# Parts of q and k stored by chunk, and loaded for two batches at a time

**Profile.** The page is one execution under the profiler, slowest core; times in us unless marked ns, Lnnn a source line. Parts: engine busy times, 40 slices in busy tenths (PEclk is TensorE's granted clock), DMA queues, the critical chain, the costliest instruction groups (busy, mean ns, idle before and its releaser), DMA issues.

```text
span 746.7 us, 8821 instructions
## 1 busy us (share of the span) xinstructions
PE 494.4 (66%) x2392; PEld 280.6 (38%) x2392; DVE 489.8 (66%) x753; ACT 295.9 (40%) x538; POOL 379.9 (51%) x329
## 2 busy tenths in 40 slices
PE   4975567777776966550399915438988866039990
PEld 2422232332332422250288702214444435028880
DVE  3984799898998998598033339457887728402333
ACT  2775444434334433030144313116777753004430
POOL 5263699999999997056235535300000005533552
PEclk9995878897887888855599959559999985559996
DMA  8904146435335433204256224982333000525634
GB/s 230 263 12 88 28 99 112 99 106 128 101 99 128 99 101 68 99 4 174 57 159 205 80 82 118 185 212 38 52 48 42 2 2 1 174 60 142 198 99 133
DMA packets 68147, 77.02 MB, mean 103 GB/s; under 512 B 7680, under 2 KB 50624, under 8 KB 67856
## 3 DMA queue, kind: packets, MB, share of 16 engines
q1 hardware_dynamic: 65168, 70.55, 38.1%
q0 software_dynamic: 2944, 6.05, 2.3%
HBM read 58.81 MB, written 17.64 MB: 102 GB/s over the span
## 4 chain that ended last, share of the span: by engine, by line
PE 32%; DVE 17%; POOL 15%; DMA 14%; issue 10%; SPq 7%; ACT 4%; POOLq 1%; DVEq 0%; ACTq 0%
DMA scr<-bc_rows 9%; PE pb L1448 8%; PE pb L1456 6%; POOL modrow L525 4%; DVE xn L888 4%; POOL xs L562 4%; PE pb L1551 4%; PE pb L1537 3%; POOL scr L525 3%; DVE big L911 3%; PE pb L1357 2%; POOL xn L516 2%; POOL scr L516 2%; DMA qk_parts<-scr 1%; DVE stats L876 1%
## 5 line engine op out<-in xcount | busy, mean ns | idle before, releaser
L747 ACT ACTIVATE pb<-big,aneg 128x510 f32 x128 | 83.0, 680 | 122.2 <-DVE hT L952 66.2
L771 ACT ACTIVATE scr<-pb,big 128x256 f32<-128x256 f32 x120 | 50.1, 471 | 122.7 <-PE pb L1448 122.2
L575 POOL DMA_INDIRECT yt<-big,rowid x60 | 57.5, 959 | 75.9 <-DVE big L1114 65.6
L1211 DVE TENSOR_REDUCE mx<-pb 128x4 f32<-128x1024 f32 x64 | 77.1, 1217 | 26.0 <-PE pb L1520 25.2
L525 POOL TENSOR_TENSOR scr<-big,scr 128x1024 f32<-128x1024 f32 x32 | 75.7, 2375 | 24.4 <-DVE big L936 16.5
L839 ACT ACTIVATE scr<-pb 128x512 f32<-128x512 f32 x128 | 71.2, 592 | 35.5 <-PE pb L1537 34.1
L952 DVE TENSOR_TENSOR_SCAN hT<-pb,modrow 128x1024 f32<-128x1024 f32 x32 | 72.5, 2277 | 9.1 <-POOL modrow L525 9.1
L1380 PE MATMUL pb<-xn,ident 128*128 128x512 f32 x128 | 73.9, 720 | 4.9 <-POOL xn L516 4.9
L525 POOL TENSOR_TENSOR modrow<-big,scr 128x1024 f32<-128x1024 f32 x32 | 76.8, 2417 | 0.0
L952 DVE TENSOR_TENSOR_SCAN scr<-pb,scr 128x1024 f32<-128x1024 f32 x32 | 72.7, 2280 | 1.7 <-POOL scr L525 1.4
L1380 PE MATMUL pb<-scr,ident 128*128 128x512 f32 x128 | 66.8, 653 | 0.0
(11 more groups left out here) (200 smaller groups left out, 886.3 us busy)
## 6 DMA issues: line engine op xcount, KB each, us to landing
scr<-bc_rows SPq DMA_DIRECT2D x64, 256.0 KB, 4.9
big<-in_blob SPq DMA_DIRECT2D x30, 515.5 KB, 3.8
modrow<-bc_rows SPq DMA_DIRECT2D x24, 256.0 KB, 3.4
big<-qk_parts SPq DMA_DIRECT2D x32, 192.0 KB, 5.2
modrow<-mod_rows SPq DMA_DIRECT2D x2, 2048.0 KB, 7.1
xs<-big SPq DMA_DIRECT2D x4, 967.5 KB, 10.4
big<-xs SPq DMA_DIRECT2D x30, 129.0 KB, 2.3
qk_parts<-scr SPq DMA_DIRECT2D x8, 384.0 KB, 7.5
```

The costliest lines, as they stand in the source:

```text
L575: nc.gpsimd.indirect_dma_start(out=yt_d[k], out_offset=bass.IndirectOffsetOnAxis(ap=rowid[:, m, q:q + 1], axis=0), in_=ysb[m][:, q * D:(q ...
L747: nc.scalar.activation(dA[n % 2][:, h, :, 1:L], dlt[:, h, ts(c, CH)].rearrange("p (b l) -> p b l", b=2)[:, :, 1:L], ACT.Exp, scale=aneg[:, ...
L771: nc.scalar.activation(h1[m][:, f, :], pb[1 + f // 2][:, (f % 2) * ET:(f % 2 + 1) * ET], func, bias=blob[m][:, O_B1 + f:O_B1 + f + 1]).the ...
L1211: V.tensor_reduce(mx[:, half, :, place, :], pairs[n % 2][:, :, :].rearrange("p k (q l) -> p k q l", q=2), AX.X, ALU.max, negate=True).then ...
```

**Starting point.**

- median of 3 runs: 755.82 us (751.06 to 756.19)
- profiled execution: 748.48 us, span 746.7 us, clock 0.81
- PE busy: 494.4 us (66%)
- DVE busy: 489.8 us (66%)
- DMA packets: 68147, of them 7680 under 512 B, 50624 under 2 KB, 67856 under 8 KB
- loads of q and k parts: x32, 192.0 KB each, 5.2 us to landing
- stores of q and k parts: x8, 384.0 KB, 7.5 us to landing

**Task.**

```python
H, hd = 16, 8
def proj(W, b):
    return (jnp.einsum('bld,ed->ble', x, W) + b).reshape(B, L, H, hd)
q, k, v = proj(Wq, bq), proj(Wk, bk), proj(Wv, bv)
scores = jnp.einsum('bqhd,bkhd->bhqk', q, k) / math.sqrt(hd)
scores = scores + bias[None, :, None, :]          # -(slope of head) * key position
attn = jax.nn.softmax(scores, axis=-1)
out = jnp.einsum('bhqk,bkhd->bqhd', attn, v).reshape(B, L, D)
return jnp.einsum('bld,ed->ble', out, Wo) + bo
```

**Modification.** The parts in memory lie by chunk, then combination, then one run of 512 positions for each of the 128 dimensions and heads. The order of the dimensions and heads (`by_dim`) is changed so that the eight heads of one parity are neighbours, and one load reads 8 KB for each row. An operand buffer holds a chunk, two batches, with rows by head and 512 positions; there are two such buffers for q and two for k, in place of four each for one batch. A load waits until the two batches of its buffer are done. The rows of the maxima are no longer one run in the buffer, and each of their transfers is made in two.

```diff
-        qk_d = dram("qk_parts", (2, KR // HD, HD, H, T), bf16)
+        qk_d = dram("qk_parts", (2, NC, KR // HD, P, CH), bf16)
...
-        qA = [big[:, k * T // 2:(k + 1) * T // 2].bitcast(bf16).rearrange("p (h l) -> p h l", h=HP) for k in range(RING)]
-        kA = [big[:, k * T // 2:(k + 1) * T // 2].bitcast(bf16).rearrange("p (h l) -> p h l", h=HP) for k in range(RING, 2 * RING)]
+        qkA = [[big[:, (2 * k + i) * T:(2 * k + i + 1) * T].bitcast(bf16).rearrange("p (h l) -> p h l", h=HP) for i in (0, 1)] for k in (0, 1)]
+        qA, kA = [[qkA[k][m // 2][:, :, m % 2 * L:(m % 2 + 1) * L] for m in range(RING)] for k in (0, 1)]
...
-                            sp.dma_start(qk_d[qk, first:first + n, :, :, ts(c, CH)].rearrange("c d h t -> (d h) c t"),
-                                         parts[j][:, p0:p0 + 1, :].to_broadcast([P, n, CH])).then_inc(s(f"parts_out{j}"), 16)
+                    for first, n in ((0, 3), (3, 2), (5, 1)):
+                        p0 = (QPART, KPART)[qk][first]
+                        part = (parts[j][:, p0:p0 + 1, :].to_broadcast([P, n, CH]), parts[j][:, 0:n, :])[qk]
+                        sp.dma_start(qk_d[qk, c, first:first + n, :, :].rearrange("r p t -> p r t"), part).then_inc(s(f"parts_out{j}"), 16)
...
-            def load_qk(b):
-                m = b % RING
-                if b >= RING:
-                    sp.wait_ge(s("sT"), (b - RING + 1) * H)
-                for par in range(2):
-                    r = par * P // 2
-                    sp.dma_start(qA[m][r:r + KR, :, :], qk_d[0, :, :, par::2, b * L:(b + 1) * L].rearrange("c d h l -> (c d) h l")
-                                 ).then_inc(s(f"qk_in{m}"), 16)
-                    sp.dma_start(kA[m][r:r + KR, :, :], qk_d[1, :, :, par::2, b * L:(b + 1) * L].rearrange("c d h l -> (c d) h l")
-                                 ).then_inc(s(f"qk_in{m}"), 16)
+            def load_qk(c):
+                if c >= 2:
+                    sp.wait_ge(s("sT"), (2 * c - 2) * H)
+                for qk in range(2):
+                    rows = qk_d[qk, c, :, :, :].rearrange("r (d s h) t -> (r d) s (h t)", d=HD, s=2)
+                    for par in range(2):
+                        r = par * P // 2
+                        sp.dma_start(qkA[qk][c % 2][r:r + KR, :, :].rearrange("p h t -> p (h t)"), rows[:, par, :]
+                                     ).then_inc(s(f"qk_in{c % 2}"), 16)
...
-                        sp.dma_start(qA[m][row:row + 1, half * QUADS:(half + 1) * QUADS, :].rearrange("p h l -> p (h l)"),
-                                     mparts[par * 2 * QUADS:(par + 1) * 2 * QUADS, half, r, :]).then_inc(s(f"max_in{half}"), 16)
+                        for q in range(2):
+                            sp.dma_start(qA[m][row:row + 1, half * QUADS:(half + 1) * QUADS, q * P:(q + 1) * P],
+                                         mparts[par * 2 * QUADS + q:(par + 1) * 2 * QUADS:2, half, r, :]
+                                         ).then_inc(s(f"max_in{half}"), 16)
 
             parts_out(0)
             chunk_in(0)
             load_qk(0)
-            load_qk(1)
             parts_out(1)
             chunk_in(1)
-            load_qk(2)
-            load_qk(3)
+            load_qk(1)
             parts_out(2)
             parts_out(3)
             load_max(0, 0)
...
                 if b + 1 < B:
                     load_max(b + 1, 0)
                     load_max(b + 1, 1)
-                if b + RING < B:
-                    load_qk(b + RING)
+                if b % 2 and b // 2 + 2 < NC:
+                    load_qk(b // 2 + 2)
...
-                    act.wait_ge(s(f"max_in{half}"), 64 * (n // 2))
+                    act.wait_ge(s(f"max_in{half}"), 128 * (n // 2))
...
-                if j == 0:
-                    pe.wait_ge(s(f"qk_in{m}"), 64 * (b // RING + 1))
+                if j == 0 and b % 2 == 0:
+                    pe.wait_ge(s(f"qk_in{b // 2 % 2}"), 64 * (b // RING + 1))
...
-                    pe.wait_ge(s(f"max_in{h // (H // 2)}"), 64 * (b + 1))
+                    pe.wait_ge(s(f"max_in{h // (H // 2)}"), 128 * (b + 1))
...
-    by_dim = lambda w: w.reshape((H, HD) + w.shape[1:]).swapaxes(0, 1).reshape(w.shape)
+    by_dim = lambda w: np.moveaxis(w.reshape((HP, 2, HD) + w.shape[1:]), (0, 1, 2), (2, 1, 0)).reshape(w.shape)
```

More of the change, by code:

```diff
@@ L373, in parts_out @@
                     sp.wait_ge(s("parts"), 2 * c + qk + 1)
-                    if qk == 0:
-                        for first, n in ((0, 3), (3, 2), (5, 1)):
-                            p0 = QPART[first]
-                            sp.dma_start(qk_d[qk, first:first + n, :, :, ts(c, CH)].rearrange("c d h t -> (d h) c t"),
-                                         parts[j][:, p0:p0 + 1, :].to_broadcast([P, n, CH])).then_inc(s(f"parts_out{j}"), 16)
[L380 to L383, removed]
-            def load_qk(b):
-                m = b % RING
-                if b >= RING:
-                    sp.wait_ge(s("sT"), (b - RING + 1) * H)
-                for par in range(2):
-                    r = par * P // 2
-                    sp.dma_start(qA[m][r:r + KR, :, :], qk_d[0, :, :, par::2, b * L:(b + 1) * L].rearrange("c d h l -> (c d) h l")
-                                 ).then_inc(s(f"qk_in{m}"), 16)
-                    sp.dma_start(kA[m][r:r + KR, :, :], qk_d[1, :, :, par::2, b * L:(b + 1) * L].rearrange("c d h l -> (c d) h l")
-                                 ).then_inc(s(f"qk_in{m}"), 16)
+                    for first, n in ((0, 3), (3, 2), (5, 1)):
[11 more added lines that the diff above has]
+                                     ).then_inc(s(f"qk_in{c % 2}"), 16)
             def chunk_in(c):
```

**Outcome.** New time over old: 1.0328, so slower.

The changed kernel takes 776.41 us (775.98 to 780.11, 4 runs), the kernel before 753.97 us (751.06 to 756.19, 4 runs). The ratio is 1.0328, with a 95% interval of 1.0296 to 1.0360: slower by 3.3%. The span of the profiled execution is 774.2 us, against 746.7. The page: 56,371 DMA packets in place of 68,147, with the same 77.02 MB; the loads of q and k are x16 of 384.0 KB, 7.5 us from issue to landing (median); the stores of q and k, still x8 of 384.0 KB, take 9.8 us and not 7.5; the mean granted clock is 0.792.

What follows compares the result with a forecast made beforehand. The prediction took the kernel around the change to be bound by transfers and their issue. Its terms, -5 + 3 + 4 = +2 us against a median of 755.8 and a profiled 748.5, meant no change: 756 us, 80% range 747 to 765.

Steps and rivals of the forecast that it cites:

- The place of the late load: Steady attention: loads of pairs 2 and 3 issued about 5.6 us into a batch, first rows used 10.2 us in.
- The rate of 8 KB pieces: Loads of q and k: about twice the rate of 512-byte pieces, 5.3 us for 1.57 MB against some 10.6.
- a term put at 4: Later loads in attention: landing at about 12.4 us, use at 10.2, leaves near 2 us of waiting twice: +4 us.
- The start: Before the first exponentials: faster loads bring stores and maxima sooner, less the cost of more maxima issues; gain about 5 us.
- the second chunk's stores: Start of attention: chunk 1's stores, behind the loads, land 5.3 us sooner, and the maxima with them.
- The doubled transfers of maxima: Steady attention: eight issues instead of four, chain 8.3 us against 7.0; about 0.4 us stays, seven times: +3 us.
- the waits for VectorE behind them: Steady attention: a TensorE wait just behind the maxima takes up 1.0 of the 1.3 us their longer chain adds.

**Why the prediction was wrong.**

I forecast 756 us, no change, in a range of 747 to 765; the changed kernel took 776.4 us, 3.3% above the one before.

The main cause is the joint load of two batches in the later part of attention. It can be issued only when both batches of its buffer are done and the transfers of maxima ahead of it in the queue are out, and then 1.57 MB must land before the first row is used. TensorE stood still for 6.6 and 7.0 us, and ran at half clock for 9.5 and 8.9 us behind these waits. With the loads alone cut by batch again, and issued as each half of the buffer came free, the kernel took 753.5 us, as the one before (ratio 0.9997). With the joint loads at the same late moment but with an eighth of the data it took 753.5 us too (ratio 1.0019). So the loss needs both: the late moment and the 1.57 MB behind it.

**The place of the late load: right.** I forecast that the load would be issued 4.6 us before its first use. The trace has the issue at 536.4 and TensorE at the point of use at 541.2, 4.8 us later. I had also made this load the largest of the costs.

**The rate of 8 KB pieces: the step that failed.** I estimated that pieces of 8 KB run at twice the rate of 512-byte pieces, and so that the load would land 6.8 us after its issue and cost 2 us of waiting twice. It landed 11.4 and 12.0 us after its issue, and TensorE waited 6.6 and 7.0 us: 13.6 us for a term put at 4. Full engines moved about 177 GB/s in 8 KB pieces and 137 to 150 in 512-byte ones. The Trainium skill, page DMA: Bandwidth & Descriptors, section Specifications, puts the least transfer for line rate at 512 bytes or more. The two rates fit this in so far as longer pieces brought little. The estimate rested on no row for such pieces. It should have had a range down to no gain at all, and that would have given waits near 7 us.

**TensorE's clock: missing from the sum.** Behind both waits the granted clock was 0.50 (1.2 GHz) for 9.5 and 8.9 us, and 16 matmuls that take 1.07 us took 1.93. With 112 extra matmuls in the first wait, which left 0.18 us of standing still, the clock stayed at 1.00 and TensorE passed the same work in 6.8 us, not 10.2. So the wait of 6.6 us cost 3.4 us more. In that run 2.4 us of them reached the next wait's end, as the next load took 1.2 us longer to land, and its whole attention was no shorter (138.6 us against 138.8), with longer stretches at 0.50 at the start and the end. Behind its second wait, of 2.1 us, the clock fell as well. The Trainium skill, page TensorE: Matmul & The Clock Gate, section Part 1: The HAM clock gate, says that "the default state is throttled, and activity releases the throttle". The trace agrees: the clock fell while TensorE stood still, and was back at 1.00 only after 9.5 and 8.9 us of dense work.

**Lateness and amount.** With loads by batch that were all issued at the changed kernel's late moment it took 769.2 us. That is 15.7 us above the loads by batch at their own time and 7.3 below the changed kernel, or 15 and 10 us by the ratios: roughly the price of being late with this much data, and of waiting for both batches. In that run eight issues in place of four held up the maxima behind them (a wait of 2.3 us), so the first of the two is likely too large for the changed kernel.

**The start: right in direction, too large.** I forecast a gain of 5 us before the first exponential scores. The profiles have 42.3 us in place of 45.0, 2.7 us, and this missed by the same rate: the second chunk's stores, forecast to land 5.3 us sooner, landed 1.7 us sooner after the first store's issue.

**The doubled transfers of maxima: not told apart in the changed kernel.** I put 3 us on them. Made alone in the kernel before they cost 6 us (ratio 1.0079, interval 1.0036 to 1.0123). With the new layout and loads by batch beside them the kernel was as fast as before, so there layout and transfers cancel. In the changed kernel the waits for maxima were 4.2 us, and the waits for VectorE behind them, which I had forecast to absorb 1.0 us a batch, fell from 6.1 us to 2.4: 0.5 us net.

With the measured sizes the sum is -2.7 (start) +0.5 (maxima) +13.6 (waits) +6.8 (clock, the 3.4 us of the first wait taken twice) = about +18, against a measured +22.4. The remaining 4 us are not assigned. In the profiles the stretches at 0.50 at the two ends of attention are longer too, 11.3 and 8.0 us against 6.6 and 5.4, but with loads by batch again they were 11.2 and 17.7 us and the kernel as fast as before, so they can't be put down to the change.

**What to carry to other kernels.**

Joining the loads of two buffers means that the buffer comes free later and that the first use waits for the last byte; look up the distance from the release of the whole buffer to its first use, and compare it with a landing time measured at that size, before counting issues saved. Don't count on longer pieces for rate unless a row shows it. Where the engine that waits is TensorE in dense work, add the slow stretch behind the wait: here 6.6 us of waiting cost 3.4 us more, of which 2.4 reached the next wait's end.

**What the runs showed that was not expected.**

- 8 KB pieces load little faster than 512-byte pieces: about 177 against 137 to 150 GB/s for full engines, and a median of 7.5 us for 384 KB against 4.7 for 192 KB.
- The clock fell to 0.50 not only at the waits of 6.6 and 7.0 us, but also behind one of 1.92 us for maxima (in the kernel before with doubled transfers) and behind ones of 2.1 to 3.5 us for loads. In that same kernel with doubled transfers it fell once more right behind waits of 0.34 and 0.85 us, while in the kernel before it stayed at 1.00 through six waits of about 1.0 us. Behind 0.18 us, after 112 extra matmuls, it stayed at 1.00 too.
- An issue of a joint load occupies SyncE's queue for 0.42 us, against 0.62 for one of a batch, although it moves twice the data.
- Matmuls that alternate between the two halves of the partitions took 0.06 us each (64 in 3.75 us), half of the 0.11 us expected: two seem to run at a time.
- Executions of the kernel before spread from 749.3 to 759.4 us within one comparison, and its profiled one was 5.5 us under the median. When the clock rose at the start of attention and fell at its end differed between the profiles: 6.6 and 5.4 us at 0.50 in the kernel before, 11.2 and 17.7 with loads by batch. A difference of 7 us between the attention stretches of two profiles did not show in their timed ratio.
